# Windowed attention: weights of two heads per transposing DMA, zero-padded q, fp32 copies of the q and k projections

### What is the reference?

```python
h = shift_token(x)                                   # half of the channels from the row above
q, k, v = jnp.split(h @ wqkv, 3, axis=-1)            # 8 heads of 64
q, k = l2norm(q) * qs, l2norm(k) * ksc
q, k = rotary_xpos(q, k)                             # x * cos * s + rotate_half(x) * sin * s
sim = jnp.einsum('bhwid,bhwjd->bhwij', bq * 8.0, bk) # windows of 512 keys, looking back
mask = (i < j) | (i > j + 512) | (j == -1)
attn = softmax(jnp.where(mask, -max, sim))
out = jnp.einsum('bhwij,bhwjd->bhwid', attn, bv)
x = x + out @ wo
```

### What does the change do?

One transposing DMA carries the exponentials of two heads (1280 columns where it was 640), issued every second slot, so SyncE's queue has 8 transposes per tile. The buffers hold 3 and 4 pairs of heads where they held 4 and 6 heads. q is written with a block of 64 zeros beside each head's 64 columns, so a head's scores contract over 128 rows and take the whole pair's k. ScalarE copies the q and k projections from PSUM to SBUF in fp32 (`qkc`); squares and rotation then read SBUF, in instructions of 1024 columns. The output projection moves from slots 0 and 1 to slots 2 and 5, its transpose from slot 6 to 7, and the projections, rotation and norms run earlier. The diff, with context cut:

```diff
@@ -26,8 +26,8 @@
...
-NEX = 4
-NAT = 6
+NEX = 3
+NAT = 4
...
@@ -245,14 +245,15 @@
...
-        self.qf = a.put("qf", [128, 2, 512], BF16)
-        self.ex = a.put("ex", [128, NEX, 640], BF16)
-        self.at = a.put("at", [128, NAT, 640], BF16)
+        self.qf = a.put("qf", [128, 2, 1024], BF16)
+        self.ex = a.put("ex", [128, NEX, 1280], BF16)
+        self.at = a.put("at", [128, NAT, 1280], BF16)
...
-        self.qpb = a.put("qpb", [128, 1024], BF16)
+        self.qpb = a.put("qpb", [128, 1536], BF16)
+        self.qkc = a.put("qkc", [128, 1024], F32)
...
@@ -361,28 +362,29 @@
     def sp_attn(self, e, cl):
...
+        self.sp_xT(e, cl, 0)
+        self.sp_xT(e, cl, 1)
         for t in range(-2, NT + 1):
             for h in range(FH):
-                i = t * FH + h - 1
-                if 0 <= i < NT * FH:
-                    self.sp_pT(e, g0 * FH + i)
-                if h == 6 and 0 <= t - 1 < NT:
+                j = (t * FH + h) // 2 - 1
+                if h % 2 == 0 and 0 <= j < NT * FH // 2:
+                    self.sp_pT(e, g0 * FH // 2 + j)
+                if h == 7 and 0 <= t - 1 < NT:
...
-                if h == 3 and 0 <= t + 1 < NT:
+                if h == 1 and 0 <= t + 1 < NT:
...
-                if h == 4 and t + 3 < NT:
-                    self.sp_xT(e, cl, t + 3)
-                if h == 0 and t == -2:
-                    self.sp_xT(e, cl, 0)
-    def sp_pT(self, e, i):
-        s = self.sems
-        m = len(ktiles(i // FH % NT))
-        if i >= NAT:
-            e.wait_ge(s["a_av"], i - NAT + 1)
-        e.wait_ge(s["a_ex"], i + 1)
-        e.dma_start_transpose(out=self.at[:, i % NAT, 0:m * 128].rearrange("p (c u) -> p c u", u=128),
-                              in_=self.ex[:, i % NEX, 0:m * 128]).then_inc(s[f"a_pd{i % NAT}"], 16)
+                if h == 5 and t + 4 < NT:
+                    self.sp_xT(e, cl, t + 4)
+    def sp_pT(self, e, j):
+        s = self.sems
+        m = len(ktiles(j // 4 % NT))
+        if j >= NAT:
+            e.wait_ge(s["a_av"], 2 * (j - NAT) + 2)
+        e.wait_ge(s["a_ex"], 2 * j + 2)
+        e.dma_start_transpose(out=self.at[:, j % NAT, 0:m * 256].rearrange("p (c u) -> p c u", u=128),
+                              in_=self.ex[:, j % NEX, 0:m * 256]).then_inc(s[f"a_pd{j % NAT}"], 16)
     def sp_oT(self, e, g):
...
@@ -394,11 +396,11 @@
     def sp_qkT(self, e, cl, t):
...
-        e.dma_start_transpose(out=self.kf[:, :, t * 128:(t + 1) * 128], in_=self.qpb[:, 512:1024]).then_inc(s["a_kd"], 16)
+        e.dma_start_transpose(out=self.kf[:, :, t * 128:(t + 1) * 128], in_=self.qpb[:, 1024:1536]).then_inc(s["a_kd"], 16)
...
-                              in_=self.qpb[:, 0:512]).then_inc(s[f"a_qd{t % 2}"], 16)
+                              in_=self.qpb[:, 0:1024]).then_inc(s[f"a_qd{t % 2}"], 16)
     def sp_xT(self, e, cl, t):
...
@@ -488,18 +490,19 @@
...
+        e.memset(self.qpb[:], 0.0).then_inc(s["a_qz"], 1)
+        self.pool_xcol(e, cl, 0)
+        self.pool_cast(e, cl, 2)
         for t in range(-2, NT + 1):
             for h in range(FH):
-                if h == 6 and 0 <= t + 2 < NT:
-                    self.pool_add(e, cl, t + 2, 1)
-                if h == 0 and 0 <= t + 1 < NT:
-                    self.pool_add(e, cl, t + 1, 0)
-                if h in (1, 2) and 0 <= t + 1 < NT:
-                    self.pool_mul(e, g0 + t + 1, 2 - h)
-                if h == 3 and t + 4 < NT:
-                    self.pool_cast(e, cl, t + 4)
-                if h == 5 and t + 2 < NT - 1:
-                    self.pool_xcol(e, cl, t + 2)
+                if h == 4 and t + 2 < NT:
+                    self.pool_add(e, cl, t + 2)
+                if h in (6, 7) and t + 2 < NT:
+                    self.pool_mul(e, g0 + t + 2, 7 - h)
+                if h == 3 and t + 5 < NT:
+                    self.pool_cast(e, cl, t + 5)
+                if h == 5 and t + 3 < NT - 1:
+                    self.pool_xcol(e, cl, t + 3)
...
@@ -522,26 +525,34 @@
...
-    def pool_add(self, e, cl, t, k):
+    def pool_add(self, e, cl, t):
...
-            e.wait_ge(s["a_mul"], 2 * g - k)
-        e.wait_ge(s[("a_c2q", "a_c2k")[k]], g + 1)
-        r = slice(k * 512, (k + 1) * 512)
-        e.tensor_tensor(self.qs[:, r], self.c1[:, r], self.c2[:, r], ALU.add).then_inc(s[("a_addq", "a_addk")[k]], 1)
+            e.wait_ge(s["a_mul"], 2 * g)
+        e.wait_ge(s["a_rot"], g + 1)
+        e.tensor_tensor(self.qs[:], self.c1[:], self.c2[:], ALU.add).then_inc(s["a_add"], 1)
     def pool_mul(self, e, g, k):
...
-            e.wait_ge(s["a_rn"], g + 1)
+            if g % NT == 0:
+                e.wait_ge(s["a_qz"], g // NT + 1)
...
-        e.wait_ge(s[("a_addq", "a_addk")[k]], g + 1)
-        r = slice(k * 512, (k + 1) * 512)
-        e.tensor_tensor(self.qpb[:, r].rearrange("p (h u) -> p h u", u=64), self.qs[:, r].rearrange("p (h u) -> p h u", u=64),
-                        self.rn[:, g % 2, 2, k * 8:k * 8 + 8].unsqueeze(2).broadcast_to([128, 8, 64]), ALU.mult).then_inc(s["a_mul"], 1)
+            e.wait_ge(s["a_add"], g + 1)
+            e.wait_ge(s["a_rn"], g + 1)
+            dst = self.qpb[:, 1024:1536].rearrange("p (h u) -> p h u", u=64)
+            src = self.qs[:, 512:1024].rearrange("p (h u) -> p h u", u=64)
+            rn = self.rn[:, g % 2, 2, 8:16].unsqueeze(2).broadcast_to([128, 8, 64])
+        else:
+            dst = self.qpb[:, 0:1024].rearrange("p (c u) -> p c u", u=256)[:, :, 0:64]
+            dst = bass.AP(dst.tensor, dst.offset, [dst.ap[0], [256, 4], [192, 2], [1, 64]])
+            src = self.qs[:, 0:512].rearrange("p (c i u) -> p c i u", i=2, u=64)
+            rn = self.rn[:, g % 2, 2, 0:8].rearrange("p (c i) -> p c i", i=2).unsqueeze(3).broadcast_to([128, 4, 2, 64])
+        e.tensor_tensor(dst, src, rn, ALU.mult).then_inc(s["a_mul"], 1)
     def pool_mlp(self, e, cl):
...
@@ -653,15 +664,21 @@
...
+        self.pe_qkv(e, cl, 0, 0, 0)
+        self.pe_qkv(e, cl, 0, 0, 1)
         for t in range(-2, NT + 1):
             for h in range(FH):
...
                     self.pe_s(e, cl, g0 * FH + i)
-                if h < 2 and 0 <= t - 2 < NT:
-                    self.pe_wo(e, cl, t - 2, h)
-                if h >= 2 and t + 2 < NT:
-                    self.pe_qkv(e, cl, t + 2, h // 2 - 1, h % 2)
+                if h in (0, 1) and t + 2 < NT:
+                    self.pe_qkv(e, cl, t + 2, 1, h)
+                if h in (2, 5) and 0 <= t - 2 < NT:
+                    self.pe_wo(e, cl, t - 2, h // 5)
+                if h in (3, 4) and t + 2 < NT:
+                    self.pe_qkv(e, cl, t + 2, 2, h - 3)
+                if h in (6, 7) and t + 3 < NT:
+                    self.pe_qkv(e, cl, t + 3, 0, h - 6)
...
                     self.pe_av(e, g0 * FH + i - LAV)
...
@@ -715,15 +729,14 @@
...
-        t, hp, hc = g % NT, 64 * (h % 2), h // 2
+        t = g % NT
...
-        q = self.qf[hp:hp + 64, t % 2, hc * 128:(hc + 1) * 128]
-        kv = self.kf[hp:hp + 64, hc, :]
+        q, kv = self.qf[:, t % 2, h * 128:(h + 1) * 128], self.kf[:, h // 2, :]
...
@@ -743,9 +756,9 @@
...
-        e.wait_ge(s[f"a_pd{i % NAT}"], 16 * (i // NAT + 1))
+        e.wait_ge(s[f"a_pd{i // 2 % NAT}"], 16 * (i // 2 // NAT + 1))
...
-            x = e.matmul(self.avb[h // 4][:, h % 4 * 65:h % 4 * 65 + 65], self.at[:, i % NAT, c * 128:(c + 1) * 128],
+            x = e.matmul(self.avb[h // 4][:, h % 4 * 65:h % 4 * 65 + 65], self.at[:, i // 2 % NAT, (i % 2 * len(kts) + c) * 128:(i % 2 * len(kts) + c + 1) * 128],
...
@@ -1072,44 +1085,43 @@
...
                     self.dve_max(e, g0 * FH + i)
-                if h == 0 and 0 <= t + 1 < NT:
-                    self.dve_ssq(e, g0 + t + 1)
-                if h == 1 and 0 <= t - 1 < NT:
-                    self.dve_nrm_av(e, g0 + t - 1, 0)
-                if h in (1, 2) and 0 <= t - 2 < NT:
-                    self.dve_res(e, cl, t - 2, h - 1)
-                if h in (4, 5) and t + 2 < NT:
-                    self.dve_rot(e, cl, t + 2, 1, h - 4)
-                if h == 5 and 0 <= t - 1 < NT:
-                    self.dve_nrm_av(e, g0 + t - 1, 1)
-                if h in (6, 7) and t + 2 < NT:
-                    self.dve_rot(e, cl, t + 2, 0, h - 6)
+                if h == 2 and t + 2 < NT:
+                    self.dve_rot(e, cl, t + 2, 0)
+                if h == 3 and t + 2 < NT:
+                    self.dve_rot(e, cl, t + 2, 1)
+                if h == 4 and t + 2 < NT:
+                    self.dve_ssq(e, g0 + t + 2)
+                if h == 3 and 0 <= t - 2 < NT:
+                    self.dve_res(e, cl, t - 2, 0)
+                if h == 6 and 0 <= t - 2 < NT:
+                    self.dve_res(e, cl, t - 2, 1)
+                if h in (1, 5) and 0 <= t - 1 < NT:
+                    self.dve_nrm_av(e, g0 + t - 1, h // 5)
...
-    def dve_rot(self, e, cl, t, k, part):
+    def dve_rot(self, e, cl, t, part):
...
-        reg = self.prj[self.prj_use(cl, t, 3 - k) % 2]
```

(76 more changed lines are left out.)

### What does the profiler show before the change?

How to read it: one execution, slowest core, us unless ns; L and a number is a source line. 1 busy time by engine, 2 the same in 40 slices (tenths; PEclk the granted TensorE clock), 3 DMA queues, 4 the chain that set the end, 5 groups by cost and what they waited for, 6 DMA issues and landing times.

```text
span 4319.2 us, 54817 instructions; the slowest of 8 cores (4303.1 to 4319.2 us)
## 1 busy us (share of the span) xinstructions
PE 3293.4 (76%) x17632; PEld 1506.5 (35%) x17632; DVE 1667.9 (39%) x3015; ACT 1017.1 (24%) x1642; POOL 1010.9 (23%) x1095
## 2 busy tenths in 40 slices
PE   0776598997775989937899047739899877498994
PEld 0333243443332444414444013314444333244441
DVE  6565321215553322133454355643221356432112
ACT  2343121103431112013332134412111234211110
POOL 2322231213222322022110022223312232233110
PEclk9887799998876999967999568859999888699997
DMA  7457391833572927142000525549556155495444
GB/s 134 73 98 109 33 116 15 78 56 68 98 111 31 119 21 74 12 115 44 1 1 1 127 41 95 98 57 103 54 49 86 35 97 96 62 95 62 44 41 156
DMA packets 888671, 303.08 MB, mean 70 GB/s; under 512 B 854550, under 2 KB 854806, under 8 KB 888396
## 3 DMA queue, kind: packets, MB, share of 16 engines
q0 software_dynamic: 394272, 137.63, 30.8%
q1 hardware_dynamic: 494124, 161.93, 19.0%
HBM read 304.68 MB, written 16.79 MB: 74 GB/s over the span
## 4 chain that ended last, share of the span: by engine, by line
PE 60%; SPq 13%; DMA 9%; DVE 7%; issue 5%; ACT 3%; POOL 3%; DVEq 0%; ACTq 0%; POOLq 0%
PE PS L819 27%; PE PS L808 15%; SPq L384 7%; PE PS L761 5%; DMA a_ofm<-a_otm 4%; PE PS L962 2%; POOL m_nrm L588 2%; SPq L397 2%; PE PS L988 2%; SPq L400 1%; SPq L408 1%; PE PS L709 1%; PE PS L730 1%; DMA n_xio<-x 1%; ACT a_ex L1433 1%
## 5 line engine op out<-in xcount | busy, mean ns | idle before, releaser
L819 PE MATMUL PS<-m_ln,m_w1b 128*128 128x512 bf16 x5504 | 1209.4, 382 | 14.5 <-DVE m_ln L1240 7.8
L819 PEld LDWEIGHTS PS<-m_ln,m_w1b 128*128 128x128 bf16 x5504 | 540.1, 98 | 678.2 <-issue 38.8
L808 PE MATMUL PS<-m_w2b,m_h 128*128 128x512 bf16 (+1 forms) x2816 | 632.1, 383 | 47.1 <-DMA m_w2b<-b2hl 47.1
L709 PE MATMUL PS<-a_wqkv,a_xs 128*128 128x512 bf16 x1536 | 415.5, 399 | 269.7 <-DMA a_xs<-a_cast 256.7
L1174 DVE SCALAR_TENSOR_TENSOR m_h<-PS,c_b1a,m_gbf 128x512 bf16<-128x512 f32 (+1 forms) x352 | 264.1, 750 | 882.9 <-ACT m_gbf L1456 882.9
L1122 DVE TENSOR_REDUCE a_mx<-PS 128x1 f32<-128x640 f32 (+4 forms) x512 | 378.2, 739 | 538.1 <-PE PS L735 533.5
L575 POOL DMA_DIRECT2D m_w1b<-fw x352 | 310.9, 890 | 961.6 <-PE PS L819 942.9
L1433 ACT ACTIVATE a_ex<-PS,a_mx 128x640 bf16<-128x640 f32 (+4 forms) x512 | 370.6, 726 | 641.0 <-DVE a_mx L1122 504.5
L1456 ACT ACTIVATE m_gbf<-PS,c_b1g 128x512 bf16<-128x512 f32 (+1 forms) x352 | 241.8, 687 | 965.9 <-PE PS L819 965.8
L761 PE MATMUL PS<-a_wo,a_ofm 128*128 128x512 bf16 x512 | 232.3, 608 | 293.1 <-DMA a_ofm<-a_otm 293.1
L808 PEld LDWEIGHTS PS<-m_w2b,m_h 128*128 128x128 bf16 (+1 forms) x2816 | 268.1, 98 | 403.1 <-issue 105.6
(11 more groups left out here) (143 smaller groups left out, 2943.3 us busy)
## 6 DMA issues: line engine op xcount, KB each, us to landing
m_w1b<-fw POOLq DMA_DIRECT2D x336, 256.0 KB, 5.8
m_w2b<-fw POOLq DMA_DIRECT2D x84, 256.0 KB, 8.0
n_xio<-x SPq DMA_DIRECT2D x32, 512.0 KB, 5.1
a_wqkv<-fw_qkv POOLq DMA_DIRECT2D x32, 384.0 KB, 19.4
a_at<-a_ex SPq DMA_TRANSPOSE x512, 2.6
x2spill<-c_X SPq DMA_DIRECT2D x16, 512.0 KB, 30.2
n_xio<-x2spill SPq DMA_DIRECT2D x16, 512.0 KB, 4.7
y<-c_X SPq DMA_DIRECT2D x16, 512.0 KB, 9.3
```

What stands on the lines that cost most here:

```text
L709: i = e.matmul(reg, self.xs[:, t % 2, fc, off:off + 128], self.wqkv[:, fc, col:col + 512], start=(fc == 0), stop=(fc == NF - 1))
L808: i = e.matmul(reg, self.h2[0:kj, j, tt * 128:(tt + 1) * 128], self.w2b[0:kj, j, oh * 512:(oh + 1) * 512], start=(j == 0), stop=(j == NH - 1))
L819: i = e.matmul(reg, w[:, fc, :], self.ln2[:, fc, off:off + 512], start=(fc == 0), stop=(fc == NF - 1))
```

### How long did it take before?

| what | us |
|---|---|
| time before, median of 2 runs | 4351.32 (4314.81 and 4387.84) |
| the profiled execution | 4320.76 |
| its span on the slowest core | 4319.2 |
| cores in it | 4303.1 to 4319.2 |
| PE busy | 3293.4 (76%) |
| DVE busy | 1667.9 (39%) |
| ACT busy | 1017.1 (24%) |
| POOL busy | 1010.9 (23%) |
| score maximum, DVE, 512 | 378.2 |
| exponentials, ACT, 512 | 370.6 |
| output projection, PE, 512 matmuls | 232.3 |

### What was predicted before the run?

It took TensorE's in-order wait for the transposing DMA queue as the bound; 4.4 and 1.5 us gained less 2.3 us given back, net 3.6 us per tile, made 230 us of 4320: 4100 us, range 3990 to 4250.

### Faster or slower?

Run time went down by 8.2%.

| | before | after |
|---|---|---|
| median time of all runs, us | 4326.13 | 3971.15 |
| fastest run, us | 4314.81 | 3961.34 |
| ratio, 95% interval | | 0.9176 (0.9165 to 0.9187) |
| span of the profiled execution, us | 4319.2 | 3959.8 |
| mean granted clock of TensorE on that core | 0.864 | 0.896 |

The change makes the kernel 8.2% faster.

The account below looks back on a forecast made before the run.

Parts of the forecast that it names:

- The queue as bottleneck: Attention stages: TensorE waits for a transposing DMA queue; 12 issues at 1.35 us fill some 16 us of a tile.
- The wait of 4.4 us taken as gone: TensorE's standstill for the transposed attention output, 4.4 us per tile; most of it was to go.
- The slow matmuls, put at 1.5 us per tile: Output projection behind the wait, 1.86 us for four matmuls; about 1.5 us per tile was to go.
- The given-back 2.3 us per tile: Estimated losses per tile from VectorE's lumps, ScalarE's two copies and the transposes in a shorter tile: 2.3 us together.
- The 1024-column instructions on VectorE: Lumps of 1024 columns in slots 2 to 4 hold up scores; part of the 2.3 us.
- The two copies on ScalarE: ScalarE gets two copies as added work; part of the 2.3 us per tile.
- The DMA part: Transposes, at DMA share 0.57 and 7% more bytes, squeeze into a shorter tile; part of the 2.3 us.
- The multiplication by 16 tiles in four stages: Attention stages: net 3.6 us per tile, times 16 tiles and four stages, gives 230 us of 4320.
- The pair's first head waiting for a double-size transpose: Weights' product stalls TensorE 1.2 us per pair, 4.8 us per tile; about 4395 us; slower by over 2%: chance 0.05.

### Why was the prediction too small?

A tile is one round of the loop over 128 rows and 8 heads, and a slot is one head of it. An attention stage has 16 of them, and a full tile is one that looks back over five blocks of 128 keys.

**The main cause.** In the kernel before, TensorE ran its instructions in order and stood 4.6 us in every 20.4 us tile for one transposing DMA, that of the attention output, and its granted clock was 0.83 in this stretch, against 1.00 in the kernel after. The standing (4.6 us) and the slow clock (2.4 us) make 7.0 of the 7.1 us by which a full tile became shorter; two smaller terms nearly cancel. Two things made that transpose late: SyncE's queue needed 12 issues at about 1.35 us for a tile, and the output projection came only two slots behind its transpose. Each remedy by itself brings about half. With two heads per transpose and nothing else the old kernel takes 4154 and 4156 us (ratio about 0.962 to the old kernel beside it), with the output projection alone moved one tile later 4125 and 4132 us (0.9537), and with both 3989 us (0.9216), against 3961 to 3971 us (0.9176) of the full change. So queue length and distance together are the cause, and these runs show it.

**The queue as bottleneck** (12 issues fill some 16 us of a tile): right as a floor that lay below the 20.4 us. With the changed kernel put back to one transpose per head a tile takes 17.1 us, its queue issuing about every 1.36 us. In the old kernel with the late projection the tile comes down to 16.8 us and no further, and the queue waits for nothing.

**The wait of 4.4 us taken as gone:** right; it measured 4.6 us and is 0 in the full tiles now.

**The slow matmuls, put at 1.5 us per tile:** too small, by 0.9 us. For the output projection's own matmuls it is about right: they keep PE busy for 3.8 us per tile before and 2.1 us after. PE as a whole is busy for 15.7 us per tile in the old kernel, and for 87.05 x 104 / 683 = 13.3 us in the old kernel with pairs and a late projection, with the same matmuls at a clock of 1.00. So the slow clock cost 2.4 us. The rest of it lies above all in the scores of the heads (L730), and hardly in the projections of the input (L709). Old kernel, then with pairs and the late projection (busy us, mean ns):

```profile
L730 PE MATMUL PS<-a_kf,a_qf 64*128 64x512 bf16 x48 | 20.7, 432 | 0.0
L709 PE MATMUL PS<-a_wqkv,a_xs 128*128 128x512 bf16 x144 | 37.1, 380 | 0.4
```

```profile
L730 PE MATMUL PS<-a_kf,a_qf 64*128 64x512 bf16 x53 | 20.5, 386 | 0.0
L709 PE MATMUL PS<-a_wqkv,a_xs 128*128 128x512 bf16 x156 | 40.0, 378 | 7.2 <-DVE c_X L1141 6.8
```

The clock followed the wait through the runs: 0.83 with 4.6 us of it per tile, 0.89 with 3.4 us, 0.92 and 0.94 with about 2 us, and 1.00 where it was gone and 1.0 to 1.2 us per tile of other waits were left. The Trainium skill, on its page "TensorE: Matmul & The Clock Gate", section "HAM oscillation — how this bites in real kernels", describes the same pattern, a DMA wait in every round of a loop and matmuls restarting at the low clock. The rows here agree with it: the four matmuls behind the wait took 1.86 us before and 1.03 us after.

**A term that was left out:** padding q to 128 rows. The prediction counted its bytes and gave it nothing on TensorE. In the changed kernel 13.3 us of PE time fall on a tile with 64 rows and 11.9 us with 128 rows (83.54 / 7), so 1.3 us less. The gap shows where a 64-row matmul is followed by a 128-row one (0.15 us against 0.05 us). The Trainium skill says on its page "TensorEngine Tiling (Array Packing)", section "Key Properties": "Mode switching requires drain". The gap in the timeline agrees. Whether the gap is such a drain was not taken apart.

**The given-back 2.3 us per tile: the step that failed most.** It had three parts, and the 2.3 us were worked out from no row. The 1024-column instructions on VectorE cost nothing that can be seen: VectorE is busy for 81.98 of 93 us, yet TensorE waits 0.9 us in seven tiles for its residual addition and 0.4 us for exponentials. The two copies on ScalarE leave it at 64.53 of 93 us. The DMA part came, as a wait of 1.2 us per tile for the transposed weights, and it belongs to the padding: with the padding alone taken out of the changed kernel it is 0.2 us, a tile takes 13.7 instead of 13.3 us, and the kernel 3973 to 3980 us. So what the padding gives on TensorE and what it takes nearly cancel, with 0.3 to 0.4 us per tile left in its favour, and of the 2.3 us almost nothing was due for the rest.

**The sum.** With measured terms it is 4.6 + 2.4 + 1.3 - 1.2 = 7.1 us per tile, and 20.4 - 13.3 = 7.1 us were measured; the prediction had 4.4 + 1.5 - 2.3 = 3.6. The agreement is bookkeeping, since a tile is what TensorE is busy plus what it waits; the experiments are what shows the causes. The 3.5 us that the prediction lacked are 0.2 of wait, 0.9 of clock, 1.3 of padding and 1.1 given back too much.

**The multiplication by 16 tiles in four stages** went the other way and hid part of the miss. The 349 us that the four stages lost are 49 times 7.1 us and not 64 times: the first rounds of a stage hold no scores yet or look back over fewer keys, and gain less. In the second stage the first four norm activations behind the first come 9.2, 11.5, 14.9 and 17.8 us apart before, and 6.2, 11.6, 9.6 and 12.7 us after. With its own 3.6 us per tile and 49 tiles the prediction would have come to about 4145 us, farther off.

**The pair's first head waiting for a double-size transpose,** named as the way to a slower kernel at 4.8 us per tile: the wait for transposed weights exists, but it is the 1.2 us per tile of above. In the old kernel with pairs alone TensorE shows none of it in its full tiles.

**The copies in fp32** are not settled alone. With the slots put back in the changed kernel, but pairs, padding and copies kept, it takes 4118 to 4133 us, and the old kernel with pairs alone 4154 us; so copies and padding are worth some 20 to 40 us together there. That the new slot order needs the copies, as they free the two projection banks early, was only argued. What makes up the last 18 to 28 us between pairs with a late projection and the full change was not taken apart either, but for the padding.

### What carries over to other kernels?

A wait on an engine that runs in order costs more than its own length: put beside it what the same matmuls take at the clock of a stretch without the wait. When a DMA arrives late, look both at how many issues stand ahead of it in its queue and at how many slots lie between its issue and its use; here either repair alone brought about half. A term for "costs of rearranging" needs rows as much as any other: VectorE at 88%, for which TensorE hardly waited, cost nothing that showed. And a gain per full tile holds for full tiles only: count how many there are.

### What did the runs show of the hardware beyond that?

- The issue of a transposing DMA on SyncE's queue hardly depended on its size in the kernel before, at a DMA share of 0.57: 1.17 to 1.20 us for 512 and 640 columns, 1.22 us for 1024. In the kernel after, at a share of 0.98, it took 1.30 to 1.36 us for 1280 columns where it stood alone, but 1.27 to 1.95 us for 512 and 1.22 to 2.09 us for 1024. At the end of the stage, where GpSimd loads the MLP's weights as well, the issues of 1280 columns took 3.6 us, and one transpose then landed 9.90 us on. The chain of waits of the kernel after:

```profile
1108.85 3.54 SPq L386
1112.53 9.90 DMA a_at<-a_ex
```

- In seven full tiles of the kernel after the 16 DMA engines were busy for 98% of the time at 159 GB/s, and transposes were 14.63 of the 14.79 MB. The Trainium skill gives, on its page "DMA: Bandwidth & Descriptors", section "Latency and other measured facts", an effective 261 GB/s for a transposing DMA in one kernel. Here the measured 159 GB/s decides. 8192 columns per tile are 2.1 MB, 13.2 us at that rate, in a tile of 13.3 us, so the DMA engines look like the next limit of this kernel, with TensorE close behind at 11.9 us; no run tested that.
